# At most two indirect transfers of GpSimd in flight, in the sort and in the hyperbolic passes

**Profiler page.** One profiled execution on the slowest core, in us unless ns is written; L12 is line 12 of the kernel. 1 busy time (PEld: TensorE's weight loads), 2 busy tenths in 40 slices (PEclk: granted clock), 3 DMA queues, 4 the chain that ended last, 5 costly groups with the idle time before them and its releaser, 6 DMA issues. The chain is left out here.

```text
span 20836.8 us, 236077 instructions
## 1 busy us (share of the span) xinstructions
PE 11790.5 (57%) x91170; PEld 10316.4 (50%) x91170; DVE 8095.6 (39%) x14652; ACT 1892.1 (9%) x3455; POOL 7507.8 (36%) x6602
## 2 busy tenths in 40 slices
PE   2223226545551455555455555466666697979897
PEld 1111115444440444444444444466666697979787
DVE  5444446445551666666466666300200201010101
ACT  0000001111110111111111111000100100000000
POOL 4455453777777555554455555000000000000000
PEclk6555556665565555555555555699899898989999
DMA  9800005555552344443344444699799696989699
GB/s 356 325 1 1 1 1 150 119 116 122 119 116 54 112 118 117 120 119 103 106 120 119 117 118 120 145 234 241 162 236 240 176 369 243 370 296 367 245 362 316
DMA packets 4230517, 3579.64 MB, mean 172 GB/s; under 512 B 3190028, under 2 KB 3543584, under 8 KB 4135413
## 3 DMA queue, kind: packets, MB, share of 16 engines
q1 hardware_dynamic: 3652213, 3055.65, 47.4%
q0 software_dynamic: 397504, 181.65, 7.1%
q10 hardware_dynamic: 179712, 327.24, 5.0%
HBM read 2223.07 MB, written 682.34 MB: 139 GB/s over the span
## 5 line engine op out<-in xcount | busy, mean ns | idle before, releaser
L737 POOL DMA_INDIRECT room<-table_hyp,pay x3328 | 3373.4, 1014 | 3016.0 <-DVEq L2086 1833.5
L1008 PE MATMUL pair<-room,side 128*128 x6656 | 1583.1, 427 | 3078.1 <-DMA side<-head_turned 2602.3
L1085 PE MATMUL pair<-room,side 128*128 128x192 bf16 x30694 | 2772.0, 251 | 859.4 <-DMA side<-mat 836.9
L1085 PEld LDWEIGHTS pair<-room,side 128*128 128x128 f16 x30694 | 2580.6, 100 | 1013.6 <-DMA side<-mat 637.2
L1085 PE MATMUL pair<-room,onehot 128*128 128x192 bf16 x31058 | 2771.8, 249 | 510.6 <-DMA onehot<-mat 492.3
L1008 PEld LDWEIGHTS pair<-room,side 128*128 128x128 f32 x6656 | 1453.8, 326 | 3191.9 <-issue 3188.7
L724 POOL DMA_INDIRECT mat<-sc x1664 | 2573.4, 1547 | 979.3 <-issue 454.7
L1085 PEld LDWEIGHTS pair<-room,onehot 128*128 128x128 f16 x31058 | 2569.2, 99 | 677.5 <-DMA onehot<-mat 587.2
L2197 DVE TENSOR_REDUCE acc<-pair 128x128 f32<-128x384 f32 (+1 forms) x314 | 145.2, 524 | 5881.1 <-PE pair L1085 5881.1
L755 POOL DMA_INDIRECT sc<-table_lin,heavy_idx x6 | 5.7, 943 | 6726.9 <-DMA table_lin<-room 6726.9
L709 POOL DMA_INDIRECT payload<-room x1600 | 1555.1, 972 | 1598.8 <-DVEq L1646 1123.7
(11 more groups left out here) (442 smaller groups left out, 14572.0 us busy)
## 6 DMA issues: line engine op xcount, KB each, us to landing
mat<-xs SPq DMA_DIRECT2D x208, 1568.0 KB
onehot<-mat SPq DMA_DIRECT2D x308, 1024.0 KB, 8.0
side<-mat SPq DMA_DIRECT2D x280, 1024.0 KB, 7.9
onehot<-mat SPq DMA_DIRECT2D x264, 896.0 KB, 7.4
side<-mat SPq DMA_DIRECT2D x240, 896.0 KB, 7.4
side<-head_turned ACTq DMA_DIRECT2D x832, 256.0 KB
onehot<-head_hots SPq DMA_DIRECT2D x208, 1024.0 KB
head_turned<-side ACTq DMA_DIRECT2D x416, 256.0 KB
```

The source lines that it names most:

```text
L737: pool.indirect_dma_start(out=rows[:, h, t, :], out_offset=None, in_=table_hyp[:, :], in_offset=bass.IndirectOffsetOnAxis(ap=pay[:, h, t, ...
L1008: last = nc.tensor.matmul(ps_heads[q % 2][:, j * TW:j * TW + TW], sel_t[:, q % 2, j * P:j * P + P], flat_tab[:, bass.ds(b * TW, TW)], star ...
L1085: last = nc.tensor.matmul(banks[c // 2][:, D3 * (c % 2):D3 * (c % 2) + D3], block_, x3[:, sources[k], :], start=j + k == 0 and c % 2 == 0, ...
```

**Timings so far.**

- time, median of 3 runs: 18185.98 us
- span of the profiled execution: 20836.8 us
- GpSimd (POOL) busy: 7507.8 us, 36%
- VectorE (DVE) busy: 8095.6 us, 39%
- ScalarE (ACT) busy: 1892.1 us, 9%
- TensorE (PE) busy: 11790.5 us, 57%
- software DMA queue q0: 397504 packets, 181.65 MB, 7.1% of 16 engines' span

**Computes.**

```python
head_emb = entity_emb[head]
tail_emb = entity_emb[tail]
rel_emb = relation_emb[relation_type]
ricci = _l2_normalize(tail_emb + rel_emb)
hyper_head = expmap0(head_emb)
hyper_tail = expmap(tail_emb, hyper_head)
hyper_rel = expmap(rel_emb, hyper_head)
res = project(mobius_add(hyper_tail, hyper_rel))
res = logmap(res, hyper_head) + ricci * 1e-07
res = jax.nn.relu(res)
sums = zeros.at[head].add(res)
counts = zeros.at[head].add(1.0)
return sums / jnp.clip(counts, 1.0, None)[:, None]
...
x = _layernorm(x + _L0_gnn_ref(...))   # two hops of the above
x = _layernorm(x + _L1_gnn_ref(...))   # segment sums and GRU, two rounds
x = _layernorm(x + _L2_gnn_ref(...))   # segment sums, two layers
x = _layernorm(x + _L3_gnn_ref(...))   # segment sums, two layers
```

**Modification.** The one semaphore of each half becomes a pair, for transfers of even and of odd number. Ahead of each transfer from the third of a half on, GpSimd waits until the transfer two before it has landed. Whoever waited for the one semaphore now waits for both of the pair.

```diff
+        def both_landed(eng, pair_, transfers):
+            for k in range(2):
+                until(eng, pair_[k], transfers // 2 * 16)
...
                     for c in range(HC):
+                        if c > 1:
+                            pool.wait_ge(sent[h][c % 2], (i * HC + c) // 2 * 16)
                         pool.indirect_dma_start(
                             out=payload[:, :], out_offset=bass.IndirectOffsetOnAxis(ap=addr[:, h, c:c + 1], axis=0),
                             in_=stage[:, h, c, :], in_offset=None,
-                            bounds_check=TILES * P - 1, oob_is_err=False).then_inc(sent[h], 16)
+                            bounds_check=TILES * P - 1, oob_is_err=False).then_inc(sent[h][c % 2], 16)
...
                 for t in range(G):
+                    if t > 1:
+                        pool.wait_ge(S["gathered", m][h][t % 2], (i * G + t) // 2 * 16)
                     pool.indirect_dma_start(
                         out=rows[:, h, t, :], out_offset=None, in_=table_hyp[:, :],
-                        in_offset=bass.IndirectOffsetOnAxis(ap=pay[:, h, t, 0:1], axis=0)).then_inc(S["gathered", m][h], 16)
+                        in_offset=bass.IndirectOffsetOnAxis(ap=pay[:, h, t, 0:1], axis=0)).then_inc(S["gathered", m][h][t % 2], 16)
...
-                until(dve, sent[h], i * (HC * 16))
+                both_landed(dve, sent[h], i * HC)
...
-                until(dve, S["gathered", m][h], (i + 1) * (G * 16))
+                both_landed(dve, S["gathered", m][h], (i + 1) * G)
```

More of the change, by code:

```diff
@@ L360, in build @@
             sem(x) for x in ("hist_counted", "count_hot", "start_ready", "ranked", "rank_read", "staged", "hot_ready"))
-        sent = [sem(f"sent_{h}") for h in range(2)]
+        sent = [[sem(f"sent_{h}_{k}") for k in range(2)] for h in range(2)]
         zeroed, turn_asked, turn_told, turn_known, x_here, table_ready, heavy_asked, heavy_told, tiles_here = (
@@ L386, in build @@
             if n < 2:
-                S["gathered", n] = [sem(f"gathered_{n}_{h}") for h in range(2)]
+                S["gathered", n] = [[sem(f"gathered_{n}_{h}_{k}") for k in range(2)] for h in range(2)]
                 for m in ("fetched", "fetch_copied", "asked", "answered", "coefficients"):
@@ L572, in run_pass @@
                     for h in range(2):
-                        until(sp, S["gathered", m][h], i * (G * 16))
+                        both_landed(sp, S["gathered", m][h], i * G)
                         until(sp, hot_made, 4 * i + (m * HOT + 2 * h - 2))
@@ L625, in _ @@
             for h in range(2):
-                sp.wait_ge(sent[h], GITERS * HC * 16)
+                both_landed(sp, sent[h], GITERS * HC)
             load_group(0)
@@ L711, in _ @@
                             in_=stage[:, h, c, :], in_offset=None,
-                            bounds_check=TILES * P - 1, oob_is_err=False).then_inc(sent[h], 16)
+                            bounds_check=TILES * P - 1, oob_is_err=False).then_inc(sent[h][c % 2], 16)
             for h in range(2):
-                pool.wait_ge(sent[h], GITERS * HC * 16)
+                both_landed(pool, sent[h], GITERS * HC)
             pool.wait_ge(zeroed, ZEROED)
@@ L747, in run_pass @@
                 for h in range(2):
-                    pool.wait_ge(S["gathered", m][h], ITERS * G * 16)
+                    both_landed(pool, S["gathered", m][h], ITERS * G)
                 meet(pool, BN[f"pass{m}"])
@@ L1795, in _ @@
             for h in range(2):
-                dve.wait_ge(sent[h], GITERS * HC * 16)
+                both_landed(dve, sent[h], GITERS * HC)
             for k in range(2):
```

**After the run.** New time over old: 1.1094, so slower.

The change makes the kernel slower: 20173.26 us, median of four runs (20148.93 to 20191.09), against 18183.42 us (18172.57 to 18191.63). The ratio is 1.1094, with an interval of 1.1078 to 1.1109: about 1,990 us more.

A forecast was written before the change was run, and what follows sets the result against it. It took the chain of VectorE, TensorE and ScalarE to set the passes' 60 us period, with GpSimd slack in both stages; effects summed to about zero, some tens of microseconds at pass starts: 18,200 us, range 18,130 to 18,430.

The forecast's parts named there:

- GpSimd sets the pace in neither stage: Sort and hyperbolic passes: GpSimd has slack, idling 17.64 us per group in the passes and 28 us per half in the sort.
- In the sort the wait is already met, with 0.36 us to spare: Sort scatters: transfer c-2 lands 1.21 us after GpSimd finishes it, before the next-but-one would start at 1.57 us.
- GpSimd's 42 us grow to 50 to 55 us, still inside 60 us: Hyperbolic passes: loads hold gathers up by 3 us or less each, yet GpSimd's time per group stays within the period.
- The way to slower: Passes: gathers landing in 5.5 us or more make 88 us per group, ending near 21,100 us; chance of slower 0.27.

**Why the prediction was wrong.**

**The main cause.** GpSimd's issuing sets the pace of the sort and, but for some 2.4 us of the 46.0 us of a group, that of the hyperbolic passes, and with two transfers in flight GpSimd has to wait until transfers land. Two scatters take 7.9 us instead of 2.55 us while large stores fill the DMA engines, and at least 2.84 us after that; two gathers take 3.5 us instead of 2.6 us. With the new waits in the sort alone the kernel took 19039.03 us, with those in the passes alone 19312.59 us, against 18205.65 us without; with the paired semaphores but no new waits it took 18214.04 us.

**"GpSimd sets the pace in neither stage": this step failed.** The prediction gave GpSimd 17.64 us of idle time per group in the passes and 28 us per half (40 scatters) in the sort. Those came from a profiled execution of 20836.8 us, 2,651 us longer than the timed median of 18185.98 us. A second profiled execution of the same kernel had a span of 18177.2 us; in it GpSimd idles for VectorE 2.8 us in 91 of the 104 groups of the passes, and in the sort nothing but 0.30 us between scatters after its 113.6 us at the start. The excess of the first sat in these two stages: about 992 us of the sort (3154 against 2162 us) and 1,594 us of the passes (6,383 against 4,789 us), 2,586 of the 2,651 us. The prediction saw the difference between span and time, and read slack from that trace all the same. The slack was the excess.

**"In the sort the wait is already met, with 0.36 us to spare": failed in two ways.** The prediction took it that a scatter lands before GpSimd needs it, as SyncE, which waits for the last one, issues 1.21 us after GpSimd has finished it. That was read at the end of the sort, with quiet DMA engines. For more than the first 900 us the engines are full, as SyncE fills a matrix with 1.5 MB stores, and there a scatter takes a median of 7.1 us to land, in the kernel before too; with two in flight GpSimd issued 228 by 950 us instead of 653, which is (653 - 228) x 1.28 = 544 us lost. In the quiet rest GpSimd did not resume as SyncE does: a scatter lands after 2.1 us, SyncE went on within 0.1 us of that, but GpSimd starts the scatter that waited 0.76 us after the landing, so two scatters take 2.84 us or more instead of 2.55 us. Between 1100 and 2100 us GpSimd issued 673 instead of 782, or 1.486 us each instead of 1.279 us; for the 1600 - 228 = 1372 left, 0.207 us each is 284 us. The two terms make 828 us; the trace shows 821 us, and the run with those waits alone 833 us.

The Trainium skill, in "DMA: Bandwidth & Descriptors", section "Anatomy of one DMA — SWDGE (gpsimd) path", puts a GpSimd transfer at about 2.0 us plus its bytes at 436 GB/s. The trace agrees where it is quiet: a median of 2.1 us for the scatters of 2 KB.

Beside the stores, and in the passes, the measured 7.1 us and the mean of 3.1 us are what counts.

**"GpSimd's 42 us grow to 50 to 55 us, still inside 60 us": the growth was undersized a little, and the bound did not exist.** The prediction let the waits for landings raise GpSimd's 42 us of issuing per group to 50 to 55 us, hidden in a period of 60 us. A group took 57.4 us with the change, or 56.0 us without the 149.4 us that GpSimd waits at the start of the second pass. But a group of the kernel before takes 4789 / 104 = 46.0 us, of which GpSimd is busy or issuing 42.1, so nearly all of the growth shows: 1,183 us over 104 groups. GpSimd's own times add up to it: 2,038 us of waits for landings, less 650 us of pauses between two gathers that these waits take in and 254 us of waits for VectorE that they replace, and some 49 us more in the rest. VectorE, which waited for a gather twice in the two passes before (69.0 us), waits in all 104 groups after (1274.4 us). Of the 832 gathers whose landing the trace tells, the median landed 2.6 us after its issue, the mean is 3.1 us, and the longest took 8.1 us. The long ones come with the 1 MB loads: where such a load was issued from 5 us before the gather to 1 us after it, the median is 4.1 us (166 gathers), elsewhere 2.6 us (666). The 2.69 us that the prediction read as a gather held up by loads is how long GpSimd was busy with one gather, and no time to landing. GpSimd waits 2415 times, 0.84 us on average.

**The way to slower was named, with the wrong price.** The prediction said that two in flight would bind if a gather took 5.5 us or more to land, as in the dense stages, and put the end near 21,100 us at a chance of 0.27 for slower. It took 3.1 us in the mean, not 5.5, and that was enough: in a group of 46 us two gathers have 2.9 us, where 60 us would have left them 3.75 us. The sort, 821 us of the loss, was no part of that way. With three or four in flight, so that more transfers share the same landing time, the kernel took 18647.1 us against 18205.65 us before: the passes recovered all but 65 of their 1,183 us, and the sort kept 360 of its 821 us, as 7.1 us is too long for four.

**What held.** The matrix of edge counts between the two stages, whose transfers already had waits four apart, did not change (3,517 us against 3,518 us), nor did the dense stages. The second semaphore of each pair and the doubled waits cost nothing that can be measured.

**What stays open.** In the kernel with both waits the passes take 5971 us, with the waits in the passes alone 5898 us; no run says where these 73 us come from. Nor does a run tell why the first profiled execution of the kernel before was so long. In it VectorE waits up to 33.3 us in the sort and ScalarE up to 33.5 us in the passes for something that the profile names only as "remote"; the second execution shows no such wait there. The six later ones, of that kernel, of the kernel with the change and of four variants, had spans within 0.1% of their own times.

**What to carry to other kernels.**

When the span of a profile is well above the timed runs, first find the stages that hold the excess, or take the profile again; slack read in such a trace may be the excess itself, and a sum of the engine's own durations (here 1600 x 1.28 us and 3328 x 1.31 us) is the safer reading. Before transfers in flight are limited, take the mean time from issue to landing, add what the engine takes to start again after a landing, and divide by the number allowed: if that is more than the engine needs for one issue, the engine waits. Here two in flight give (7.1 + 0.76) / 2 = 3.9 us beside the stores and (2.15 + 0.76) / 2 = 1.5 us in the quiet sort, against 1.28 us for one issue, and (3.1 + 0.26) / 2 = 1.7 us for the gathers, against 1.31 us. The landing alone, 2.15 / 2 = 1.1 us in the quiet sort, would have shown no loss there. Look the landing up in each stage by itself, with the traffic that stage has, and not at a quiet end.

**What was not expected of the hardware.**

A scatter that waited starts late. With the new waits in the sort alone, GpSimd starts it 0.76 us after the landing that it waited for (0.761 to 0.766 us in nine of ten), beside the large stores as in the quiet part. SyncE, at the end of the sort with the whole change, issued its next load 2984.46 - 2982.29 = 2.17 us after the last scatter's issue, within 0.1 us of a landing of 2.1 us. In the passes a gather that waited mostly starts 0.26 us after the landing; no run says why scatters and gathers differ. A wait that was met long ago costs nothing: the scatter-adds have one ahead of nearly each, and mostly follow each other by 0.30 us.

Small scatters are slowed by large stores, but do not stand behind them: in that same run the stores of 1.5 MB took a median of 37.9 us to land, and the scatters of 2 KB beside them 7.1 us.
